# A depthwise 5x5 convolution after group norm: VectorE's order of blocks, the split of the blocks, and the place of the totals

## The edit

VectorE makes the patches two pairs ahead instead of three, and makes them between the swapped and the wide blocks of an iteration instead of after both. A channel's 19 blocks are 16 wide and 3 swapped ones instead of 15 and 4. The totals of the upper half of the partitions are no longer issued at the end of channel 1 but in channel 2, after that channel's first wide matmul.

```diff
-AHEAD = 3
+AHEAD = 2
-CROSSED = 4
+CROSSED = 3
@@ channel @@
                 if lead:
                     to_wide(j, c, lower, 0, 1, start=True)
+                if between is not None and c == EVENT + 1:
+                    between(upper)
                 if late:
...
                     to_wide(*one, upper, -1, 0, stop=True).then_inc(wide_made, 1)
-                if between is not None:
+                if between is not None and c == EVENT:
                     between(lower)
...
                     to_crossed(*two, upper, 0, 1, stop=True).then_inc(crossed_made, 1)
-                if between is not None:
-                    between(upper)
@@ quads of TensorE @@
-                    channel(t * CG + c, j, c, statistics if c == EVENT and not last else None)
+                    channel(t * CG + c, j, c, statistics if not last else None)
@@ quads of VectorE @@
                         from_crossed(t - (p == 0), (p - 1) % PAIRS)
                     if p == 0 and not last:
                         scale_of(t + 1)
-                    from_wide(t, p)
                     if not (last and ahead >= PAIRS):
                         to_patches(t + ahead // PAIRS, j + ahead // PAIRS, ahead % PAIRS)
+                    from_wide(t, p)
```

## The computation

```python
x: (16, 256, 128, 128) float32, weight: (256, 1, 3, 3)

def _gn(v, G=32, eps=1e-5):            # group norm over 8 channels x 128 x 128
    g = v.reshape(B_, G, C_ // G, H_, W_)
    m = jnp.mean(g, axis=(2, 3, 4), keepdims=True)
    s = jnp.var(g, axis=(2, 3, 4), keepdims=True)
    return ((g - m) / jnp.sqrt(s + eps)).reshape(v.shape)

# kernel: 5x5, 8 taps of weight at POS, their negatives at NEG, 9 zeros
conv = jax.lax.conv_general_dilated(x, kernel, window_strides=(1, 1), padding=[(2, 2), (2, 2)],
                                    feature_group_count=C)
return x + conv(_gn(x), weight)
```

## Where the time went without the edit

| | |
|---|---|
| Time, median of 3 runs | 2172.21 us (2171.37 to 2174.21) |
| Profiled execution: time, span | 2172.82 us, 2170.2 us |
| TensorE matmul busy | 2121.3 us (98%) |
| TensorE weight load busy | 1556.6 us (72%) |
| VectorE busy | 1875.1 us (86%) |
| ScalarE busy | 1865.0 us (86%) |
| GpSimd busy | 1495.1 us (69%) |
| Chain that ended last | PE 72%, POOL 14%, issue 10% |
| Granted TensorE clock, mean | 0.998 of full speed |

### Profiler output for the unedited kernel

How to read it: one execution, slowest core, us unless ns; L and a number is a source line. 1 busy time by engine, 2 the same in 40 slices (tenths; PEclk the granted TensorE clock), 3 DMA queues, 4 the chain that set the end, 5 groups by cost and what they waited for, 6 DMA issues and landing times.

```text
span 2170.2 us, 74278 instructions
## 1 busy us (share of the span) xinstructions
PE 2121.3 (98%) x25696; PEld 1556.6 (72%) x25696; DVE 1875.1 (86%) x2731; ACT 1865.0 (86%) x3058; POOL 1495.1 (69%) x1285
## 2 busy tenths in 40 slices
PE   6999999999999999999999999999999999999997
PEld 4677777777777777777777777777777777777775
DVE  6888888888888888888888888888888888888886
ACT  5888888888888888888888888888888888889882
POOL 1667777677776677776777766777767777767775
PEclk9999999999999999999999999999999999999999
DMA  9799999999999999999999999999999999999996
GB/s 198 183 252 251 254 254 253 254 255 252 255 252 260 256 251 259 254 253 252 258 255 252 259 253 254 254 254 252 254 257 254 254 251 257 255 253 253 257 239 156
DMA packets 1114708, 538.51 MB, mean 248 GB/s; under 512 B 65968, under 2 KB 1114544, under 8 KB 1114576
## 3 DMA queue, kind: packets, MB, share of 16 engines
q1 hardware_dynamic: 1111040, 535.56, 99.1%
q10 hardware_dynamic: 3536, 1.79, 0.4%
HBM read 268.65 MB, written 268.44 MB: 247 GB/s over the span
## 4 chain that ended last, share of the span: by engine, by line
PE 72%; POOL 14%; issue 10%; ACT 1%; DVE 1%; DMA 1%; POOLq 0%; ACTq 0%; DVEq 0%
PE wide L220 53%; PE crossed L227 17%; POOL xt L447 12%; PE totals L284 2%; POOL bands L441 2%; DMA xt<-x_dram 1%; ACT u L385 0%; ACT unused L367 0%; POOLq L445 0%; DVE z L506 0%; PE wide L324 0%; DVE patches L489 0%; ACT unused L353 0%; ACTq L159 0%; DVE sums L538 0%
## 5 line engine op out<-in xcount | busy, mean ns | idle before, releaser
L220 PE MATMUL wide<-patches,bands 64*64 64x480 f32 x12288 | 1938.3, 572 | 4.4 <-DVE patches L489 2.8
L447 POOL TENSOR_TENSOR xt<-xt,z 128x532 f32<-128x532 f32 x1024 | 1337.6, 1323 | 639.9 <-DVE z L506 639.2
L220 PEld LDWEIGHTS wide<-patches,bands 64*64 64x64 f32 x12288 | 989.2, 132 | 229.2 <-issue 7.7
L227 PE MATMUL crossed<-patches,bands 64*64 64x128 f32 x12288 | 1005.6, 273 | 14.4 <-DVE z L506 1.7
L227 PEld LDWEIGHTS crossed<-patches,bands 64*64 64x64 f32 x12288 | 766.5, 132 | 310.0 <-issue 260.0
L497 DVE STREAM_TRANSPOSE z<-wide 128x960 f32<-128x960 f32 x512 | 605.7, 1183 | 200.7 <-PE wide L220 187.2
L489 DVE STREAM_TRANSPOSE patches<-u 128x1216 f32<-128x1216 f32 x512 | 718.4, 1403 | 1.3 <-ACT u L385 1.2
L367 ACT ACTIVATE unused<-xt,minus_mean 128x1024 f32<-128x1024 f32 x512 | 589.1, 1151 | 22.1
L385 ACT ACTIVATE u<-xt,shift,scale 128x1024 f32<-128x1024 f32 x512 | 594.2, 1233 | 4.4 <-DVE shift L478 3.8
L353 ACT ACTIVATE unused<-xt 128x1024 f32<-128x1024 f32 x504 | 535.4, 1062 | 23.8 <-DMA xt<-x_dram 6.3
L506 DVE STREAM_TRANSPOSE z<-crossed 64x256 f32<-64x256 f32 x1024 | 458.5, 448 | 38.9 <-PE crossed L227 2.7
(11 more groups left out here) (21 smaller groups left out, 126.3 us busy)
## 6 DMA issues: line engine op xcount, KB each, us to landing
xt<-x_dram SPq DMA_DIRECT2D x2040, 128.0 KB, 3.2
out_dram<-xt SPq DMA_DIRECT2D x2032, 128.0 KB, 2.7
out_dram<-xt SPq DMA_DIRECT2D x24, 64.0 KB, 1.9
xt<-x_dram ACTq DMA_DIRECT2D x8, 128.0 KB, 9.2
out_dram<-xt ACTq DMA_DIRECT2D x8, 64.0 KB, 2.1
xt<-taps_dram ACTq DMA_DIRECT2D x4, 48.0 KB
mask<-band_mask_dram ACTq DMA_DIRECT2D x1, 15.0 KB
```

Of the source, the lines that this page charges most:

```text
L220: return nc.tensor.matmul(wide[halves[half], (j * CG + c) % WIDES, 0:WIDE * BLK], weights(c, rows, shift, half), moving(j, c, rows, shift) ...
L227: return nc.tensor.matmul(crossed[halves[1 - half], (j * PAIRS + c // 2) % CROSSINGS, at:at + CROSSED * BLK], weights(c, rows, shift, half ...
L447: nc.gpsimd.tensor_tensor(result, result, z[:, c % ZR, :, 0:OUTW], ALU.add).then_inc(added, 1)
```

## On the chip

Change in run time: +2.6%.

The changed kernel takes 2227.53 us (2226.34 to 2232.7) against 2172.21 us: a ratio of 1.0257, 95% interval 1.0243 to 1.0271, 55 us or 0.43 us for each of the 128 steps. First three groups from the page of the kernel before (line, engine, operation, shapes, count; busy us and mean ns of one; idle time before them with what ended most of it), then busy times, the chain that ended last and groups from the page of the changed kernel.

The account below looks back on a forecast made before the run. TensorE and VectorE bound the steady loop by turns. A four-pair step sums to (3.79 + 0.4) + 4.8 + 3.8 + 3.9 = 16.7 us against 16.49; 0.2 x 128 steps = 26 us more, so 2,198 us, between 2,145 and 2,235.

Parts of the forecast that it names:

- small operations: VectorE's five operations in the pair with the statistics: 0.98 us, beginning about 0.9 us after the pair's start.
- the pair behind the statistics: VectorE's small operations 0.98, patches 1.40, wide block 1.25, then 0.14 us: next pair starts 4.7 to 5.0 us later.
- a saving of 0.25 us: TensorE, pair before the 4.8 us one: moving the totals away saves about 0.25 us there.
- the sum: A step of four pairs: (3.79 + 0.4) + 4.8 + 3.8 + 3.9 = 16.7 us, against 16.49 now.
- The pair before: First pair in the step's sum, ahead of the 4.8 us one: 3.79 + 0.4 us.
- The two plain pairs: Last two pairs in the step's sum, 3.8 and 3.9 us; 4.0 at worst, partly absorbed by lag.
- The order by itself: VectorE's wide block, which frees accumulators TensorE needs two pairs later, comes last: next start 4.0 us at worst, over 3.79.
- The columns: TensorE's fullest array quarter streams 1,120 columns a channel instead of 1,088: a pair costs 3.79 us, 0.11 more.
- The forecast's way to a faster kernel: Swapped matmuls' waits, 1.3 us a step, vanish and wide block comes in time: half a microsecond less, 2,110 us; chance 0.29.

## Afterwards

### Why the prediction was right in direction and forecast less than half of the loss

**The main cause.** The totals' second half, issued behind the next channel's first wide matmul, delays the group-norm root, and in VectorE's new order everything that TensorE waits for stands behind that root. Shown by the run with that one part put back, order and split left as changed: 2171.8 us, the time before (0.9998, 0.9988 to 1.0007), against 2227.5 us with it. The move costs 56 us in this company, the other two parts together nothing measurable.

**How it costs.** ScalarE read the totals 0.78 us after their last matmuls began, against 0.32 us with them at the end of channel 1, although they began at the same moment against the work around them. In the step looked at VectorE waited 0.49 us for the root, then took 0.97 us of small operations, 1.37 us to the wide block's start and 1.21 us for it, and TensorE's next pair began 0.1 us after that block. Such a step takes 16.94 us, against 16.48 with the totals early; 0.46 us x 128 steps is 59 us, against 56 measured. VectorE's idle time ahead of the first of the small operations grew by 55.7 us (14.8 to 70.5), as much as the kernel lost.

**Why the totals are read late.** In the changed kernel, and with VectorE's old order or the old split put back in it, ScalarE's read came, in a typical step, 0.07 us after the modelled end of the wide matmul issued ahead of them, with 512 and with 480 columns; in the four kernels with early totals it came 0.04 us after the totals' own modelled end. The Trainium skill, "TensorE: Matmul & The Clock Gate", Part 3 (section "The mechanism"), states that matmuls end in the order in which they are issued, also when they lie in different tiles. The trace agrees with these 0.07 us. That the order of ends is what delays the signal was not tried by itself.

**It takes the new order, and the split doubles it.** Times in us by VectorE's order, split of the blocks and place of the totals:

| Order, split | Totals early | Totals late | Late costs |
|---|---|---|---|
| old, 15/4 (kernel before) | 2172.2 | not run | |
| old, 16/3 | 2202.7 | 2196.4 | -6 |
| new, 15/4 | 2167.9 | 2196.6 | 29 |
| new, 16/3 (late: the changed kernel) | 2171.8 | 2227.5 | 56 |

VectorE's idle time ahead of the reciprocal grows in all three pairs (9.3 to 56.0 us, 13.3 to 52.3, 14.8 to 70.5), but in the old order, where the wide block comes ahead of the patches, the kernel still gains from the move. With early totals the new order gains 5 us with the 15/4 split (2167.9 against 2173.1 for the kernel before in the same comparison) and 31 with 16/3; with late totals and 16/3 it loses 31 (2196.4 to 2227.5). So one part turned another's gain into a loss of the same size. The move of the totals alone in the kernel before was not run.

**Direction and range.** The prediction said slower, 2,198 us within 2,145 to 2,235; 2,227.5 lies inside, but the forecast loss was 26 us and the measured one 55. It named the place: the pair behind the statistics, with small operations, patches and wide block in a row ahead of the next start. That holds: 5.29 us, the longest pair of the step. The direction is in good part luck: the order and the columns, which were its reasons for a loss, cost nothing together, and the part that it counted as a saving made the loss.

**The step that failed.** It booked the totals' move as a saving of 0.25 us in the pair that holds the statistics, and put no price on a later root. The saving is there: that pair took 3.91 us with late totals and 4.43 with early ones, 0.52 less. But a sooner start of channel 2 is worth nothing here: with the totals early or late, VectorE's swapped blocks began 8.21 us after the fourth pair's start, and the next pair waited for VectorE's wide block anyway. What the move does cost is the wait for the root, 0.49 us in the step looked at and 55.7 us in all.

**The term that was mis-sized by it.** It let the small operations begin about 0.9 us after the pair's start and gave this pair 4.8 us in the sum. They began 1.64 us after: 0.65 us as with the totals put back, 0.52 us because TensorE started sooner while VectorE did not, and 0.49 us of waiting for the root (read from two runs, the three add up to 1.66). So the pair took 5.29 us, 0.5 more than the sum has. The pair before, put at 4.2 us with the saving taken off, took 3.91, 0.3 less. The two plain pairs, put at 3.8 and 3.9, measured 3.79 and 3.96. Together that is about 0.25 us a step more than the sum's 16.7, which is why 26 us were forecast and 55 came.

**The order by itself was feared too much.** By its sum the order and the split would have cost 0.2 us a step even with some saving from the totals. Without the totals' move they cost nothing: the order alone gained 0.24%.

**The columns.** It charged 0.11 us a pair for 32 more columns in the fullest quarter of the array. Where nothing else holds a pair that is what it takes, 3.79 us. Over 512 pairs it would make 55 us, the measured loss; that agreement is chance. The split alone cost 30 us in the old order, 4 us in the new one with early totals, and 31 with late ones, where the wait for the root grew from 52.3 to 70.5 us beside it. In the old order, then, half of the columns' price is not paid, and in the new order with early totals nearly all of it. Why just these shares was not taken apart further.

**The other side.** The forecast's way to a faster kernel, 2,110 us, was that swapped matmuls no longer wait for VectorE (1.3 us a step by its count; the list of waits between 400 and 1600 us gives 146 us, 2.0 a step) and that the wide block comes in time. In the changed kernel those waits fell to 53 us, and waits for the wide block came in their place. With the totals put back no wait of swapped matmuls stands in that list, and the waits ahead of wide matmuls' weight loads fall from 80 to 19 us; the time was 2171.8 us all the same.

### What to carry to other kernels

Ask of a small matmul not when it can start but when its end is signalled: issued behind a long one it may be signalled later, and a chain of other engines pays for that. Before work is moved off the busiest engine's path, look which engine the next wait is for; a head start that ends in a wait for another engine is worth nothing, and whatever delays that engine is paid in full. Changes made in a bundle should be undone one at a time at the changed end, since the same part can gain in one company and lose in the other.

### What was not expected of the hardware

Four matmuls of 8 columns, begun at the same moment against their surroundings, had their result read by ScalarE 0.32 us after their start when no wide matmul of the next channel was ahead of them (the same in four kernels), and 0.78 us after it behind one of 512 or 480 columns in another tile of the array (0.86 us, 1015.63 to 1016.49, with VectorE's old order put back).
